# Linear attention beside a gated feed-forward: other weight queue order, 129-column outputs, deviation by logarithm

### What is the reference?

```python
xn = layernorm(x)                                  # eps 1e-5
# linear attention with decay, 16 heads of 128
q, k, v = heads(xn @ Wq), heads(xn @ Wk), heads(xn @ Wv)
pq, pk = elu(rope(q)) + 1, elu(rope(k)) + 1
b = clip(sigmoid(xn @ Wg + bg), 0.8, 0.9995)
S = S * b + pk[:, None] * v[None, :]               # for every token in turn
z = z * b + pk
y = (pq @ S) / (sum(pq * z) + 1e-6)
s = y @ Wo + bo
# feed-forward, int32 weights with zero point 128 and one scale a row, 2048 -> 5632 -> 2048
h = silu(xn @ deq(gate)) * (xn @ deq(up))
out = x + s * silu(h @ deq(down))
```

### What was edited?

Five things change. (1) In the layer norm, 1/sqrt(v) is no longer a square root on ScalarE and a reciprocal on VectorE, but exp(-ln(v)/2), both on ScalarE. (2) Two weight tiles of the second gate stage, queued by GpSimd among those of the first down stage, are queued behind the last of them. The reload of xnT (xr), 16 pieces beside the first down stage, is spread over 24 steps in place of 16, and the sums over it (x_sums) come 5 steps later. (3) The first five weight tiles are queued at once, with no wait for x between them; x's third and fourth blocks wait for q's weights and no longer for v's. (4) On TensorE, k and q of the second unit are projected ahead of v of the first. (5) The values carry a column for the denominator, so that one matmul of 129 columns gives output and denominator; three heads go to one bank and the fourth to another, and VectorE's operations on them are split in two.

```diff
--- before.py
+++ after.py
@@ -97,7 +97,7 @@
 
     qb = work("qb", 128, 512, BF16, 1024)
     kb = [work(f"kb{i}", 128, 512, BF16, 1024) for i in range(2)]
-    vb = [work(f"vb{i}", 128, 512, BF16, 1024) for i in range(2)]
+    vb = [work(f"vb{i}", 128, HG * 129, BF16, HG * 129 * 2) for i in range(2)]
     qkT = work("qkT", 128, 1024, BF16, 2048)
     Am = work("Am", 128, 512, BF16, 1024)
     yb = Am
@@ -190,7 +190,7 @@
         small_in, bg_in, wg_in = sem("small_in"), sem("bg_in"), sem("wg_in")
         x_in, rope_in = sems("x_in", 2), sems("rope_in", 2)
         w_in = [sems(f"w_in{i}h", 2) for i in range(6)]
-        ln_ve, std_act, xn_act, xt_mm, xnT_act = sem("ln_ve"), sem("std_act"), sem("xn_act"), sem("xt_mm"), sem("xnT_act")
+        ln_ve, log_act, std_act, xn_act, xt_mm, xnT_act = sem("ln_ve"), sem("log_act"), sem("std_act"), sem("xn_act"), sem("xt_mm"), sem("xnT_act")
         logit_mm, adec_mm, dec_ve, dec_exp = sem("logit_mm"), sem("adec_mm"), sem("dec_ve"), sem("dec_exp")
         k_mm, q_mm, v_mm = sem("k_mm"), sem("q_mm"), sem("v_mm")
         k_rot, q_rot = sem("k_rot"), sem("q_rot")
@@ -220,6 +220,10 @@
         def heads(t):
             return t[:].rearrange("p (h j) -> p h j", h=HG)
 
+        def head_out(h):
+
+            return pb[7][:, 256:385] if h == 3 else pb[5][:, h * 129:(h + 1) * 129]
+
         def halves(t):
             return t[:].rearrange("p (h x j) -> p h x j", h=HG, x=2)
 
@@ -268,9 +272,10 @@
                 e.dma_start(wgb[:], wg_h).then_inc(wg_in, 16)
                 weights(0, "k", 0)
                 e.iota(t1k[:, 0:128], pattern=[[1, 128]], channel_multiplier=-1, **kw).then_inc(iota_done, 1)
-                e.wait_ge(x_in[1], 16)
                 weights(1, "q", 0)
                 weights(2, "v", 0)
+                weights(3, "k", 1)
+                weights(4, "q", 1)
                 for w in range(NU + 2):
                     if w == 3:
                         e.wait_ge(xn_act, 4)
@@ -288,10 +293,6 @@
                         e.tensor_tensor(t1k[:], t1k[:], t2k[:], ALU.add).then_inc(k_add, 1)
                         e.wait_ge(q_rot, w + 1)
                         e.tensor_tensor(t1q[:], t1q[:], t2q[:], ALU.add).then_inc(q_add, 1)
-                    if w == 1:
-                        e.wait_ge(x_in[1], 32)
-                        weights(3, "k", 1)
-                        weights(4, "q", 1)
 
                     if w in (27, 31):
                         o = 0 if w == 27 else 3
@@ -324,14 +325,14 @@
                     ffn_weights(m)
                 for tp in range(2):
                     if tp:
+
+                        ffn_weights(NB + 1)
+                        ffn_weights(NB + 2)
                         e.wait_ge(down_mm, 2 * DT - 2)
                         for m in (NB, *range(NB + 3, 2 * NB)):
                             ffn_weights(m)
                     for dt in range(DT):
                         d = tp * DT + dt
-
-                        if tp == 0 and dt in (10, 12):
-                            ffn_weights(NB + dt // 2 - 4)
                         for hf in range(2):
 
                             if dt == 0:
@@ -364,9 +365,9 @@
                 e.dma_start(bg_sb[:], bg_h).then_inc(bg_in, 16)
                 rope_load(0)
                 rope_load(1)
-                e.wait_ge(w_in[0][1], 16)
                 x_load(1)
-                e.wait_ge(w_in[2][1], 16)
+
+                e.wait_ge(w_in[1][1], 16)
                 x_load(2)
                 x_load(3)
                 for w in range(NU + 2):
@@ -413,12 +414,12 @@
                             e.dma_start(ein_s[n % 2][:], s_sp[dt, :, c0:c0 + 512]).then_inc(es_in[n % 2], 16)
                             e.dma_start(ein_x[n % 2][:], xT_h[dt * 128:(dt + 1) * 128, c0:c0 + 512]
                                         ).then_inc(ex_in[n % 2], 16)
-                        if tp == 0 and 4 <= i < 20:
+                        if tp == 0 and 3 <= i < 27 and i % 3:
 
                             if i == 4:
                                 e.wait_ge(xn_out, 16)
                                 e.wait_ge(p3_mm, NB)
-                            a = (i - 4) * LH
+                            a = ((i - 3) // 3 * 2 + i % 3 - 1) * LH
                             e.dma_start(xr[:, a:a + LH], xn_sp[:, a:a + LH]).then_inc(xr_in, 16)
                         if i:
                             dt, c0 = (i - 1) // 2, tp * LH + (i - 1) % 2 * 512
@@ -528,26 +529,21 @@
                     e.wait_ge(masked, u + 1)
                     if c < NC - 1:
                         for h in range(HG):
-                            e.matmul(pb[7][:, 264 + h:265 + h], kb[u % 2][:, h * 128:(h + 1) * 128],
+                            e.matmul(pb[7][:, 388 + h:389 + h], kb[u % 2][:, h * 128:(h + 1) * 128],
                                      ainv_b[:, a0 + h:a0 + h + 1], start=True, stop=True)
                     for h in range(HG):
-                        q = qkT[:, h * 128:(h + 1) * 128]
-                        a = Am[:, h * 128:(h + 1) * 128]
+
                         if c:
-                            e.matmul(pb[7][:, 256 + h:257 + h], q, S[:, h * 129 + 128:h * 129 + 129],
+                            e.matmul(head_out(h), qkT[:, h * 128:(h + 1) * 128], S[:, h * 129:(h + 1) * 129],
                                      start=True, stop=False)
-                            e.matmul(pb[5][:, h * 128:(h + 1) * 128], q, S[:, h * 129:h * 129 + 128],
-                                     start=True, stop=False)
-                        e.matmul(pb[7][:, 256 + h:257 + h], a, ainv_b[:, a0 + h:a0 + h + 1],
-                                 start=(c == 0), stop=True)
-                        mm = e.matmul(pb[5][:, h * 128:(h + 1) * 128], a, vb[u % 2][:, h * 128:(h + 1) * 128],
+                        mm = e.matmul(head_out(h), Am[:, h * 128:(h + 1) * 128], vb[u % 2][:, h * 129:(h + 1) * 129],
                                       start=(c == 0), stop=True)
                     mm.then_inc(numer_mm, 1)
                     if c == NC - 1:
                         return
                     for h in range(HG):
                         mm = e.matmul(pb[6][:, h * 128:(h + 1) * 128], kb[u % 2][:, h * 128:(h + 1) * 128],
-                                      vb[u % 2][:, h * 128:(h + 1) * 128], start=True, stop=True)
+                                      vb[u % 2][:, h * 129:h * 129 + 128], start=True, stop=True)
                     mm.then_inc(state_mm, 1)
 
                 def out_proj(dt, tb, k0, k1):
@@ -574,8 +570,14 @@
                     if k1 == KT:
                         mm.then_inc(wo_mm, 1)
 
+                def project_ahead():
+
+                    e.wait_ge(xnT_act, 4)
+                    project(1, "k")
+                    project(1, "q")
+
                 for w in range(-1, NU + 2):
-                    if 0 <= w < NU:
+                    if 0 <= w < NU and w != 1:
                         if SEQ[w][0] == 0:
                             e.wait_ge(xnT_act, 2 * (SEQ[w][1] + 1))
                         project(w, "k")
@@ -596,6 +598,8 @@
                         transpose_x(t, w)
                     for t in at_step(w - 1):
                         decays(t, w)
+                    if w == 0:
+                        project_ahead()
                     if 0 <= w < NU:
                         project(w, "v")
                     if w == NU:
@@ -674,7 +678,7 @@
                     for i in range(4):
                         e.bn_stats(bnst[:, i * 6:(i + 1) * 6], xb[b][:, i * 512:(i + 1) * 512]
                                    ).then_inc(ln_ve, 1)
-                    e.wait_ge(ln_ve, 7 * t + 4)
+                    e.wait_ge(ln_ve, 6 * t + 4)
                     if t:
                         e.wait_ge(std_act, t)
                     e.bn_aggr(mv[:], bnst[:].rearrange("p (a b) -> p a b", b=6)).then_inc(ln_ve, 1)
@@ -684,8 +688,6 @@
                     e.wait_ge(std_act, t + 1)
                     if t >= 2:
                         e.wait_ge(xn_act, t - 1)
-                    e.reciprocal(p[:, 0:1], p[:, 2:3]).then_inc(ln_ve, 1)
-                    e.wait_ge(ln_ve, 7 * t + 6)
                     e.tensor_scalar(out=p[:, 1:2], in0=mv[:, 0:1], scalar1=-1.0, scalar2=p[:, 0:1],
                                     op0=ALU.mult, op1=ALU.mult).then_inc(ln_ve, 1)
 
@@ -747,7 +749,8 @@
                     if u >= 2:
                         e.wait_ge(numer_mm, u - 1)
                         e.wait_ge(state_mm, n_state(u - 2))
-                    e.tensor_tensor(heads(vb[u % 2]), heads(pb[2]),
+                    e.tensor_copy(heads(vb[u % 2])[:, :, 128:129], ainv[:, a0:a0 + HG][:, :, None])
+                    e.tensor_tensor(heads(vb[u % 2])[:, :, 0:128], heads(pb[2]),
                                     ainv[:, a0:a0 + HG][:, :, None].broadcast_to([128, HG, 128]), ALU.mult
                                     ).then_inc(v_fin, 1)
 
@@ -763,11 +766,14 @@
                     g, c = SEQ[u]
```

(24 more changed lines are left out.)

### What does the profiler show before the change?

One profiled execution on the slowest core, in us unless ns is written; L12 is line 12 of the kernel. 1 busy time (PEld: TensorE's weight loads), 2 busy tenths in 40 slices (PEclk: granted clock), 3 DMA queues, 4 the chain that ended last, 5 costly groups with the idle time before them and its releaser, 6 DMA issues.

```text
span 2817.6 us, 42653 instructions; the slowest of 8 cores (2789.8 to 2817.6 us)
## 1 busy us (share of the span) xinstructions
PE 2734.9 (97%) x14896; PEld 1310.6 (47%) x14896; DVE 1436.2 (51%) x2511; ACT 959.4 (34%) x1035; POOL 324.0 (11%) x382
## 2 busy tenths in 40 slices
PE   4999999999999999999999999979999999999999
PEld 2555555555555444444444444434444444444444
DVE  2666666666665000666666642213667666652222
ACT  2555554333333113444444410001444444420000
POOL 0222222322222000000000000000000000000000
PEclk8999999999999999999999999989999999999999
DMA  7611115601122542444444469987444544558875
GB/s 153 132 58 43 58 42 107 108 22 74 44 74 41 139 118 92 96 84 87 90 90 90 84 113 169 195 159 155 75 85 88 90 90 87 88 103 160 167 156 124
DMA packets 75840, 283.91 MB, mean 101 GB/s; under 512 B 8816, under 2 KB 17136, under 8 KB 57072
## 3 DMA queue, kind: packets, MB, share of 16 engines
q0 software_dynamic: 27792, 172.04, 35.2%
q1 hardware_dynamic: 47840, 109.13, 13.7%
HBM read 409.14 MB, written 44.04 MB: 161 GB/s over the span
## 4 chain that ended last, share of the span: by engine, by line
PE 84%; DMA 8%; DVE 3%; issue 2%; ACT 1%; SPq 0%; POOL 0%; DVEq 0%; ACTq 0%; POOLq 0%
PE pb L632 38%; PE pb L446 18%; PE pb L665 16%; PE pb L572 8%; DMA ein_x<-xT 4%; DMA wsl<-wv 2%; DVE bnst L675 1%; DMA wsl<-wk 1%; DMA ein_s<-s_sp 1%; PE pb L543 1%; PE pb L509 1%; PE pb L539 1%; PE pb L457 0%; PE pb L480 0%; PE pb L489 0%
## 5 line engine op out<-in xcount | busy, mean ns | idle before, releaser
L446 PE MATMUL pb<-wsl,xnT 128*128 128x512 bf16 x3072 | 704.1, 383 | 23.1 <-DMA wsl<-wq 16.2
L665 PE MATMUL pb<-gu,wdb 128*128 128x512 bf16 x2816 | 611.4, 380 | 19.1 <-DVE wdb L905 19.1
L889 DVE TENSOR_TENSOR gset<-pb,gset 128x512 f32<-128x512 f32 x616 | 422.7, 686 | 379.8 <-PE pb L632 349.5
L446 PEld LDWEIGHTS pb<-wsl,xnT 128*128 128x128 f16 x3072 | 293.6, 98 | 348.9 <-issue 36.8
L665 PEld LDWEIGHTS pb<-gu,wdb 128*128 128x128 bf16 x2816 | 275.8, 98 | 354.3 <-issue 24.9
L632 PE MATMUL pb<-xnT,wsum 128*128 128x512 f16 x1408 | 332.6, 379 | 0.0
L1041 ACT ACTIVATE raw<-raw,nzero 128x4096 f16<-128x4096 f16 x88 | 325.4, 3698 | 9.4 <-DMA raw<-wgu 9.4
L632 PE MATMUL pb<-xnT,raw 128*128 128x512 f16 x1408 | 318.3, 379 | 0.0
L632 PE MATMUL pb<-xt,raw 128*128 128x512 f16 x1408 | 318.3, 379 | 0.0
L1097 ACT ACTIVATE eg<-pb,sd_sb 128x512 f32<-128x512 f32 x64 | 44.0, 687 | 591.7 <-PE pb L665 591.7
L949 DVE TENSOR_TENSOR eg<-eg,ein_s 128x512 f32<-128x512 f32 x64 | 44.3, 691 | 393.6 <-ACT eg L1097 320.5
(11 more groups left out here) (107 smaller groups left out, 2409.0 us busy)
## 6 DMA issues: line engine op xcount, KB each, us to landing
raw<-wgu POOLq DMA_DIRECT2D x88, 1024.0 KB, 9.1
wdb<-wd POOLq DMA_DIRECT2D x64, 704.0 KB, 11.4
xb<-x SPq DMA_DIRECT2D x16, 1024.0 KB, 5.0
s_sp<-sst SPq DMA_DIRECT2D x16, 1024.0 KB, 8.3
ein_s<-s_sp SPq DMA_DIRECT2D x64, 256.0 KB, 10.2
ein_x<-xT SPq DMA_DIRECT2D x64, 256.0 KB, 10.1
yT<-eg SPq DMA_DIRECT2D x64, 256.0 KB, 9.0
wsl<-wk POOLq DMA_DIRECT2D x8, 1024.0 KB, 15.8
```

Source lines behind the costliest of these rows:

```text
L446: mm = e.matmul(pb[i][:], xcols(k, c), wsl[slot][:, k * 512:(k + 1) * 512], start=(k == 0), stop=(k == KT - 1))
L665: mm = e.matmul(pb[e_slot(n) % 8][:], wdb[dt % 2][:, k * 128:(k + 1) * 128], gu[:, a:a + 512], start=(k == 0), stop=(k == FKT - 1))
L889: e.tensor_tensor(etiles(m)[new][:], prod(m, p)[:], etiles(m)[i][:], ALU.add).then_inc(signal, 1)
```

### What were the times without the change?

| what | before |
|---|---|
| median of 3 runs | 2822.41 us (2810.03 to 2961.36) |
| profiled execution | 2818.93 us, span of its slowest core 2817.6 us |
| spans of the 8 cores | 2814.1, 2789.8, 2811.7, 2791.4, 2809.5, 2792.7, 2791.7, 2817.6 us |
| busy share: TensorE, VectorE, ScalarE, GpSimd | 97%, 51%, 34%, 11% |
| chain that ended last | TensorE 84%, DMA 8%, VectorE 3% |
| moved by the software queue, by the hardware queue | 172.04 MB, 109.13 MB |

### What happened to the run time?

Run time went down by 1.1%.

The undisturbed runs of the changed kernel took 2781.5 and 2784.5 us; those of the kernel before beside them took 2810.0 to 2822.4 us. The ratio is 0.9891, with a 95% interval of [0.9869, 0.9912]: 1.1% faster, about 31 us of 2822 (2822.41 x 0.0109). The forecast was 2774 us, 48 us less. (Undisturbed means without the lower granted clock that some cores showed in three of the five runs of the changed kernel, so that medians over all runs say nothing here.)

What follows compares the result with a forecast made beforehand. The prediction took TensorE, busy for nearly the whole span, to bound the kernel. Its terms summed as 15 + 13 + 14 + 6 = 48 us saved, giving 2774 us, with a range of 2748 to 2798 us.

Steps and rivals of the forecast that it cites:

- direction and range: Whole kernel: 2748 to 2798 us; faster by over 2% 0.33, within 2% 0.64, slower by over 2% 0.03.
- all four terms of the forecast: First down projection's queue order 15 us, recurrence's narrow matmuls 13, head 14, table loads 6; 48 us saved in sum.
- The gate tiles behind down's weights: First down projection: moving two 1 MB tiles ends TensorE's wait for wdb, 25 us, about 10 come back; net 15 us.
- came back at the end: Start of second gate stage: 8 MB at 167 GB/s take 48 us against 38 us of products; about 10 us wait.
- the price of the old wait, 25 us: First down projection: cores without the wait for wdb end some 25 us earlier, so 25 us on the slowest core.
- The 129 columns: Recurrence: eight narrow matmuls fall away in most of 64 units, 0.2 us each, 13 us.
- The sentence that VectorE's extra small operations have room: Recurrence: VectorE can take the extra small operations, beside a forecast gain of 13 us.
- The head: Kernel's start: earlier weights, k and q of unit two before v, fill about a third of two waits; 14 us.
- moved v forward: Head: earlier weights and the new order of projections also bring v sooner, within the 14 us.
- The table loads: Waits for qkT, 10.7 us, follow ScalarE's table switches; they go if logarithm and exponential share a table: 6 us.

### Why the forecast of direction and range held, and which terms were mis-sized

The kernel got 1.1% faster, 31 us, where 48 us were forecast. The main cause is a shorter stretch of projections and recurrence: up to the output projection it fell from 874.0 to 849.9 us (mean of the cores), by 24.1 us. With one part alone put into the kernel before it was shorter by 8.6 us (deviation as exp(-ln(v)/2)), 8.1 us (the head: first weights queued at once, k and q of unit two ahead) and 7.8 us (129 columns), 24.5 us in sum. The queue order, alone (with the spread reload of xnT, which no run separates from it), took another 0.24% (0.14 to 0.35%), 6.8 us, off the slowest core. Together that is 31.3 us, of which about 1 us comes back, as said at the end of this section. So all four terms of the forecast are there with their sign, and direction and range held; the sum came out 17 us lower because three of the four were priced too high.

Counted by units (from one unit's transposes of k on TensorE to another's, us), it is seen where in the stretch each part counts:

| kernel | span's start to unit 5, mean (range) | unit 5 to 29 | unit 29 to 64 |
|---|---|---|---|
| before | 128.0 (124.9 to 131.3) | 338.7 | 423.2 |
| deviation alone | 125.7 (120.6 to 131.2) | 332.3 | 423.2 |
| head alone | 119.6 (117.9 to 121.2) | 338.7 | 423.2 |
| 129 columns alone | 126.8 (123.6 to 129.6) | 338.1 | 416.8 |
| queue order alone | 126.4 (123.6 to 129.2) | 338.7 | 423.2 |
| all, the changed kernel | 116.4 (115.4 to 117.5) | 332.1 | 416.8 |

From unit 5 on the eight cores of a kernel agree within 0.3 us, and the changed kernel's 13.0 us are those of the deviation and the columns, 13.4 us. Ahead of unit 5 cores and runs differ by several us: the queue order changes nothing there, and its mean still lies 1.6 us below that of before. Only the head stands out from that, with 8.4 us.

**The gate tiles behind down's weights: forecast 25 - 10 = 15 us, measured 6.8.** The mechanism held on both sides. In the kernel before, TensorE waited up to 17.6 us in the middle of the first down projection behind two 1 MB gate tiles, and that wait left the stretch. It came back at the end, as forecast at about 10 us: with this part alone the slowest core waited 7.2 us for the first tile of the second gate stage. The term that was mis-sized is the price of the old wait, 25 us, read as the distance between the spans of cores with it and without it (quiet cores) in one profiled execution. Part of that distance was never this wait: the cores with it already began unit 5 some 5 us later, and their first down stage was longer by 17.1 us in the mean. In the profiled executions with the columns, the head or the deviation alone, which leave this stage as it was, the wait made it 10.8 to 14.3 us longer. The return has one cause: with that first tile queued ahead of the two others in the changed kernel, it was ready for its subtraction 10.3 us after its issue in place of 20.1 us, and the first down stage was 303.7 to 304.5 us on seven of eight cores.

**The 129 columns: forecast 13 us, measured 7.8.** TensorE's work shortened as computed, 0.16 to 0.11 us a head, some 12 us in all. From unit 29 on it counts, 6.4 us; between unit 5 and 29 only 0.6 us. The sentence that VectorE's extra small operations have room was wrong for these units: in every second one VectorE also does the statistics of a layer norm, and TensorE's transposes wait for its scaled outputs, before the change too. The extra operations made VectorE's way to them 0.2 us longer (5.37 to 5.57 us), which takes back what the next unit gains; the profile shows TensorE's wait for them rise from 1.6 us in 3 pieces to 4.8 us in 13. An engine half idle can still be the last one that a step waits for.

**The head: forecast 14 us, measured 8.1.** The gain is about what k and q of unit two take, 3.45 us each, done in the time in which TensorE waits for v's weights. The forecast also moved v forward; it moved by 1.4 us on a quiet core. The earlier queueing did fill the transfers in the first 80 us (shares 0.76 and 0.63 before, 0.95 and 1.01 after), but with the weights of unit two as well. The wait of 14 to 16 us for the first normalised x was never touched. Whether the queueing without the new order gives anything was not run.

**The table loads: forecast 6 us if logarithm and exponential share a table, measured 8.6 over the whole stretch, 6.4 where the cores agree.** They do share one: 30 loads of 1283 ns became one. The Trainium skill's page "ScalarE: Activation LUTs" says, in its section on table sets, that one set holds both exp and ln, so that a logarithm followed by an exponential needs one load; this case's trace agrees, with one load left in the whole stretch. Between unit 5 and 29 each layer norm's step is 0.5 to 0.6 us shorter. Half of that is the forecast wait, for qkT (12.0 to 6.6 us in total on a quiet core); the other half lies in front of the recurrence's first matmuls, which begin 3.45 us behind the start of the projections ahead of them in place of 3.76 us, and the profile names no releaser there. That the loads alone did this, and not the reciprocal that left VectorE with them, is likely but not shown.

A cost that the forecast did not have: at the start of the output projection the granted clock is 0.5 (1.2 GHz) on seven cores of the changed kernel and on one before, and the first matmuls there follow one another by 0.43 us in place of 0.22. Those cores took 224.4 to 224.6 us for that stage, the other ones 222.9 to 223.1. Just ahead of it, in the last unit, TensorE waits 0.8 us and 0.9 us for VectorE, where it waited 0.6 us and 0.8 us before. With the 129 columns alone it was five cores; with the other parts alone none, one and two. That fits the columns as its cause; no run shows it.

### What carries over to other kernels?

Price a wait in the stage in which it lies, on cores that have it and cores that don't, and from several runs; the distance between whole spans holds whatever else those cores lost. And when a transfer is moved to the back of a queue, ask what stands behind it that is needed first. Here the first tile needed stood behind two that were needed 12 and 24 us later. A total of waits for one tile can stay where it is although one of its causes is gone and another one has come: read the pieces, or undo the one part. Where a change gives an engine more small operations, that engine may have room on average and still end later in the steps that count.

### What did the runs show of the hardware?

In the kernel before, the long wait in the first down stage hit exactly one core of each of the pairs 0/1, 2/3, 4/5 and 6/7 (first down stage 318 to 326 us against 304 to 306 us). The Trainium skill's page "HBM Reference" says in its opening part and its specifications that the two cores of a pair share one memory domain's bandwidth. The split follows the pairs, which fits, but no run here shows that this bandwidth was used up, or separates the memory from other things that a pair might share.

The core that is hit is behind from the start: it began unit 5 at 130.2 to 131.3 us, its neighbour at 124.9 to 125.7. Which of the two it is changes from run to run, but in 116 of 124 pairs, in the undisturbed runs of the kernel before beside the experiments, the spans of the two lie 8 us or more apart. Why only one core of the two is hit stays open.
